# Work moved between VectorE, ScalarE and GpSimd in the prologue of a sparse attention kernel, with input loaded at once and selection spread past the projections

### Which function is being tuned?

```python
def attn(x, qkv_w, wo_w, iq_w, ik_w, iw_w):          # x: layernormed
    qkv = (x @ qkv_w.T).reshape(B, S, 3, 16, 8).transpose(2, 0, 3, 1, 4)
    Q, K, V = rope(qkv[0]), rope(qkv[1]), qkv[2]
    iq = (x @ iq_w.T).reshape(B, S, 4, 64); ik = x @ ik_w.T; iw = x @ iw_w.T
    dots = einsum('bthd,bsd->bths', iq, ik)
    index_scores = sum(relu(dots) * iw[..., None], axis=2)
    _, top_idx = top_k(where(causal, -1e9, index_scores), 64)
    bias = 0 where selected, -1e30 elsewhere
    logits = einsum('bhtd,bhsd->bhts', Q, K) / sqrt(8) + bias
    out = einsum('bhts,bhsd->bhtd', softmax(logits), V)
    return out.transpose(0, 2, 1, 3).reshape(B, S, D) @ wo_w.T

x = x + attn(layernorm(x), ...)
x = x + gelu(layernorm(x) @ w1 + b1) @ w2 + b2
```

### What was edited?

Normalising goes from VectorE (subtract and multiply) to ScalarE (scale and shift, the shift made on GpSimd with the inverse root). The subtraction that gives the rests goes from VectorE to GpSimd, and the fill of `k_op` from GpSimd to VectorE. The input of all eight pieces has a buffer of its own and is loaded at the start. Moments and inverse roots run two pieces ahead. The squared norms of the heads and their maxima are taken a turn later. Index scores and selection start in turn 1 rather than 2, and are planned over 1.25 times the turns: what lies past the end is done among and behind the small operations of the bound. The first two head groups are loaded in four halves, in turns 4 to 7, rather than all in turn 2.

```diff
--- before.py
+++ after.py
@@ -121,20 +122,25 @@
 SLOTS = 4
-FIRST = 2
+FIRST = 1
+HEADS_FROM = 4
+FIRST_END = 1.25
 def plan_first():
     slots = SLOTS * (GROUPS * B + 1 - FIRST)
-    start = windows(0.05, 0.90)
+    start = windows(0.05, FIRST_END)
     chunks_at = [[] for _ in range(slots)]
     for c, aim in enumerate(chunk_times(start, 0.0)):
         chunks_at[max(1, min(slots - 1, int(aim * slots + 1)))].append(c)
-    rounds_at = [[] for _ in range(slots)]
+    rounds_at = [[] for _ in range(slots + 1)]
     for p in range(PAIRS):
         for r in range(ROUNDS):
             when = start[p] + (start[p + 1] - start[p]) * r / ROUNDS
-            rounds_at[min(slots - 1, int(when * slots + 1))].append((p, r))
+            rounds_at[min(slots, int(when * slots + 1))].append((p, r))
     return chunks_at, rounds_at
@@ -351,14 +357,14 @@
                                         ALU.mult).then_inc(self.s_sel, 1)
-def load_head_group(sp, t, q_op, k_op, s_qk, b, hg):
+def load_head_group(sp, t, q_op, k_op, s_qk, b, hg, halves=(0, 1)):
     r = hg % 2
     rows = slice(32 * hg, 32 * hg + 32)
     q = t["q_parts"][b, :, rows, :].rearrange("p (d h) t -> d p (h t)", h=HL)
     k = t["k_parts"][b, :, rows, :].rearrange("p (d h) t -> d p (h t)", h=HL)
-    for e in range(2):
+    for e in halves:
         at = HALF * e
         for part, n in enumerate(Q_RUNS):
             q_dst = q_op[at:at + DK * n, r].rearrange("p h t -> p (h t)")
@@ -393,11 +399,12 @@
         peak2 = sb("peak2", [P, 2, HEADS], F32)
         peak_t = sb("peak_t", [HEADS, 2], F32)
         peak_product = sb("peak_product", [HEADS, 1], F32)
-        xs = sb("xs", [P, 2, NT, D], F32)
+        xs = sb("xs", [P, NA, NT, D], F32)
         stats = sb("stats", [P, NT, 6], F32)
-        mv = sb("mv", [P, NT, 2], F32)
-        var = sb("var", [P, NT], F32)
-        rstd = sb("rstd", [P, NT], F32)
+        mv = sb("mv", [P, 2, NT, 2], F32)
+        rstd = sb("rstd", [P, 2, NT], F32)
+        shift = sb("shift", [P, 2, NT], F32)
+        var = sb("var", [P, 2, NT], F32)
         xn = sb("xn", [P, NT, D], F32)
         xT = sb("xT", [P, 3, BANK], F32)
         by_cos = sb("by_cos", [P, 2, BANK], F32)
@@ -411,8 +418,9 @@
         s_w = sem("weights_loaded")
         s_id = sem("identity_loaded")
         s_tab = sem("tables_loaded")
-        s_x = [sem(f"x_loaded{h}") for h in range(2)]
+        s_x = [sem(f"x_loaded{n}") for n in range(NA)]
         s_pow = sem("power_filled")
+        s_root_ch = sem("inverse_root_chain")
         s_var = sem("variances_ready")
         s_rstd = sem("rstd_ready")
         s_xn = sem("xn_ready")
@@ -459,7 +467,7 @@
         @block.sync
         def _(sp):
             def load(n):
-                sp.dma_start(xs[:, n % 2], t["x"][n // 2, n % 2]).then_inc(s_x[n % 2], 16)
+                sp.dma_start(xs[:, n], t["x"][n // 2, n % 2]).then_inc(s_x[n], 16)
             def store(n, a):
                 cols = slice((n % 2) * BANK, (n % 2 + 1) * BANK)
@@ -483,11 +491,9 @@
             sp.dma_start(sin[:], t["sin"]).then_inc(s_tab, 16)
             sp.dma_start(head_of[:], t["head_of"]).then_inc(s_tab, 16)
             sp.dma_start(identb[:], t["identb"]).then_inc(s_tab, 16)
+            for n in range(2, NA):
+                load(n)
             for m in range(NA + 1):
-                if m + 2 < NA:
-                    sp.wait_ge(s_xn, m + 1)
-                    load(m + 2)
                 if m < NA:
                     store_index(m)
                 if m == NA - 1:
@@ -498,12 +504,13 @@
                 if m:
                     for a in (0, 1):
                         store(m - 1, a)
-                if m == FIRST:
-                    sp.wait_ge(s_st[0], 16 * 2 * FIRST)
+                if m == HEADS_FROM:
+                    sp.wait_ge(s_st[0], 16 * 2 * GROUPS)
                     sp.wait_ge(s_init, 2)
-                    load_head_group(sp, t, q_op, k_op, s_qk, 0, 0)
-                    load_head_group(sp, t, q_op, k_op, s_qk, 0, 1)
+                if HEADS_FROM <= m < HEADS_FROM + 4:
+                    hg, e = (m - HEADS_FROM) // 2, (m - HEADS_FROM) % 2
+                    load_head_group(sp, t, q_op, k_op, s_qk, 0, hg, (e,))
             sp.wait_ge(s_st[0], 16 * 2 * NA)
             sp.wait_ge(s_st[1], 16 * (NA - 2))
@@ -518,32 +525,18 @@
                         sel.select(dve, picks, 0, p, r)
             def moments(n):
-                x = xs[:, n % 2]
-                dve.wait_ge(s_x[n % 2], 16 * (n // 2) + 16)
+                x = xs[:, n]
+                dve.wait_ge(s_x[n], 16)
+                dve.wait_ge(s_var, n)
                 for j in range(NT):
                     chain.mark(nc.vector.bn_stats(stats[:, j], x[:, j]))
                 chain.wait()
+                if n >= 2:
+                    dve.wait_ge(s_rstd, n - 1)
                 for j in range(NT):
-                    chain.mark(nc.vector.bn_aggr(mv[:, j], stats[:, j]))
-                chain.wait()
-                nc.vector.tensor_scalar(var[:], mv[:, :, 1], EPS, None, ALU.add).then_inc(s_var, 1)
-            def normalise(n):
-                dve.wait_ge(s_rstd, n + 1)
-                if n:
-                    dve.wait_ge(s_t, n)
-                for j in range(NT):
-                    last = nc.vector.tensor_scalar(xn[:, j], xs[:, n % 2, j], mv[:, j, 0:1], rstd[:, j:j + 1],
-                                                   ALU.subtract, ALU.mult)
-                last.then_inc(s_xn, 1)
-            def rest_of(n, a):
-                if n:
-                    dve.wait_ge(s_lo, 2 * n)
-                dve.wait_ge(s_hi, 2 * n + a + 1)
-                nc.vector.tensor_tensor(rest[:, a], rot[:, a], parts[:, a, 0], ALU.subtract).then_inc(s_rest, 1)
+                    last = nc.vector.bn_aggr(mv[:, n % 2, j], stats[:, j])
+                last.then_inc(s_var, 1)
             def rope(n, a):
@@ -562,59 +555,75 @@
                 nc.vector.tensor_tensor(peak[:], ps[:, 3, 0:2 * NT * HEADS], peak[:], ALU.max).then_inc(s_peak, 1)
             chain.link(nc.vector.memset(peak[:], 0.0))
+            nc.vector.memset(q_op[:], 0.0).then_inc(s_init, 1)
             moments(0)
-            normalise(0)
+            moments(1)
             for m in range(NA + 1):
-                if m + 1 < NA:
-                    moments(m + 1)
-                if m == 0:
-                    nc.vector.memset(q_op[:], 0.0).then_inc(s_init, 1)
+                if m + 2 < NA:
+                    moments(m + 2)
                 fill(m, 0)
-                if m + 1 < NA:
-                    normalise(m + 1)
                 fill(m, 1)
+                if m >= 2:
+                    take_peaks(m - 2)
                 if m:
                     if m == 1:
+                        nc.vector.memset(k_op[:], 1.0).then_inc(s_init, 1)
                         dve.wait_ge(s_tab, 64)
                     rope(m - 1, 0)
                     rope(m - 1, 1)
                 fill(m, 2)
-                if m:
-                    rest_of(m - 1, 0)
-                    rest_of(m - 1, 1)
-                    take_peaks(m - 1)
                 fill(m, 3)
+            left = iter(FIRST_ROUNDS[-1])
+            def next_round():
+                for p, r in itertools.islice(left, 1):
+                    sel.select(dve, picks, 0, p, r)
+            chain.mark(nc.vector.memset(bound["row"][:], 0.0))
+            chain.link(nc.vector.memset(bound["value"][:, 1:2], 0.5))
+            next_round()
+            take_peaks(NA - 1)
             dve.wait_ge(s_peak, NA)
             nc.vector.tensor_reduce(peak2[:], peak[:].rearrange("p (a j h) -> p a h j", a=2, j=NT), AX.X,
                                     ALU.max).then_inc(s_pk, 1)
+            next_round()
             dve.wait_ge(s_pt, 1)
             chain.link(nc.vector.tensor_reduce(peak_t[:], ps[0:HEADS, 1, 0:2 * P].rearrange("h (a t) -> h a t", a=2),
                                                AX.X, ALU.max))
             nc.vector.tensor_tensor(peak_product[:], peak_t[:, 0:1], peak_t[:, 1:2], ALU.mult).then_inc(s_pk, 1)
-            chain.link(nc.vector.memset(bound["row"][:], 0.0))
-            chain.link(nc.vector.memset(bound["value"][:, 1:2], 0.5))
+            next_round()
             dve.wait_ge(s_hb, 1)
             nc.vector.tensor_reduce(bound["value"][:, 0:1], ps[0:1, 2, 0:HEADS], AX.X, ALU.max).then_inc(s_sqb, 1)
             dve.wait_ge(s_sqb, 1)
             chain.link(nc.vector.tensor_scalar(bound["exact"][:], bound["value"][:, 0:1],
                                                (SAFE / LOGIT_SCALE) ** 2, None, ALU.is_gt))
+            next_round()
             dve.wait_ge(s_root, 1)
             chain.link(nc.vector.tensor_scalar(bound["value"][:, 3:4], bound["value"][:, 2:3], -1.01, None, ALU.mult))
             chain.link(nc.vector.tensor_scalar(bound["row"][:], bound["row"][:], bound["value"][:, 3:4], None, ALU.add))
+            for p, r in left:
+                sel.select(dve, picks, 0, p, r)
```

(51 more changed lines are left out.)

### Where does the old version spend its time?

The page is one execution under the profiler, slowest core; times in us unless marked ns, Lnnn a source line. Parts: engine busy times, 40 slices in busy tenths (PEclk is TensorE's granted clock), DMA queues, the critical chain, the costliest instruction groups (busy, mean ns, idle before and its releaser), DMA issues. The chain is left out here.

```text
span 780.6 us, 16194 instructions
## 1 busy us (share of the span) xinstructions
PE 622.0 (80%) x6116; PEld 250.3 (32%) x6116; DVE 494.0 (63%) x1188; ACT 494.8 (63%) x748; POOL 312.1 (40%) x392
## 2 busy tenths in 40 slices
PE   4768658753288896888989988888998989859996
PEld 2333223321132222232322323322223223237774
DVE  6438498999428598555779968679996000033441
ACT  2467557531256686677778877878887898814442
POOL 4336536422559683668462677463000000010110
PEclk9889688885578999898999999999999999959999
DMA  4213622242100308122134230321335522021310
GB/s 126 67 42 105 168 79 95 81 125 78 42 2 1 83 2 138 35 73 58 52 72 123 52 82 8 103 58 37 73 82 113 131 70 50 2 79 51 88 55 28
DMA packets 32415, 54.81 MB, mean 70 GB/s; under 512 B 3248, under 2 KB 22608, under 8 KB 29264
## 3 DMA queue, kind: packets, MB, share of 16 engines
q1 hardware_dynamic: 31760, 51.66, 25.3%
q0 software_dynamic: 576, 2.10, 0.9%
HBM read 38.51 MB, written 15.20 MB: 69 GB/s over the span
## 5 line engine op out<-in xcount | busy, mean ns | idle before, releaser
L1148 ACT ACTIVATE probs<-ps_s 128x1024 f32<-128x1024 f32 (+3 forms) x352 | 268.5, 818 | 39.5 <-PE ps_s L1034 38.0
L343 DVE MAX8 best<-index 128x8 f32<-128x256 f32 (+7 forms) x256 | 180.5, 746 | 13.0 <-DVEq L201 13.0
L346 DVE MATCH_REPLACE8 index<-best,index 128x256 f32<-128x256 f32 (+7 forms) x256 | 188.1, 742 | 0.0
L1050 PE MATMUL ps_o<-probs,v_op 128*9 128x512 f32 (+3 forms) x1536 | 163.1, 498 | 7.4 <-ACT out_t L1155 5.4
L1030 PE MATMUL ps_s<-hidden_t,identb 64*64 64x512 bf16 (+3 forms) x1408 | 122.4, 346 | 31.1 <-ACT probs L1148 27.3
L263 PE MATMUL dots_ps<-idx 64*128 64x512 f32 (+3 forms) x384 | 97.6, 588 | 38.9 <-ACT relu L274 31.9
L1034 PE MATMUL ps_s<-q_op,k_op 51*64 51x512 bf16 (+3 forms) x1408 | 118.1, 332 | 0.0
L274 ACT ACTIVATE relu<-dots_ps 128x1024 f32<-128x1024 f32 (+3 forms) x96 | 78.0, 813 | 59.9 <-PE dots_ps L263 49.8
L322 POOL TENSOR_TENSOR index<-index,relu 128x512 f32<-128x512 f32 (+3 forms) x108 | 109.6, 1015 | 9.0
L1265 DVE RECIPROCAL recip<-ps_t 128x16 f32<-128x16 f32 x32 | 8.1, 254 | 137.0 <-PE ps_t L1065 128.5
L1030 PEld LDWEIGHTS ps_s<-hidden_t,identb 64*64 64x64 bf16 x1408 | 41.1, 106 | 149.0 <-ACT probs L1148 87.1
(11 more groups left out here) (93 smaller groups left out, 703.7 us busy)
## 6 DMA issues: line engine op xcount, KB each, us to landing
q_op<-q_parts SPq DMA_DIRECT2D x32, 192.0 KB
k_op<-k_parts SPq DMA_DIRECT2D x32, 192.0 KB
index_rows<-kept SPq DMA_DIRECT2D x6, 768.0 KB, 3.8
q_op<-q_parts SPq DMA_DIRECT2D x32, 128.0 KB
k_op<-k_parts SPq DMA_DIRECT2D x32, 128.0 KB
q_parts<-parts SPq DMA_DIRECT2D x8, 384.0 KB, 2.7
k_parts<-parts SPq DMA_DIRECT2D x8, 384.0 KB, 2.7
idx<-index_rows SPq DMA_DIRECT2D x6, 512.0 KB, 5.8
```

Source lines behind the costliest of these rows:

```text
L343: chain.mark(nc.vector.max(self.best[:, e], scores))
L346: chain.mark(nc.vector.match_replace(scores, self.best[:, e], scores, TAKEN))
L1050: last = nc.tensor.matmul(ps_o[VW * hl:VW * hl + DK + 1, t0 - BANK * g:BANK], v_op[:, b % 2, j, HL * hg + hl, :], probs[:, k % PB, hl, 0:w ...
L1148: nc.scalar.activation(probs[:, k % PB, 2 * p:2 * p + 2, 0:wd], pair_banks[(2 * k + p) % banks][:, :, 0:wd], ACT.Exp, scale=LOGIT_SCALE).t ...
```

### What were the times without the change?

| | before |
|---|---|
| median of three runs | 786.29 us |
| profiled execution | 782.42 us, span 780.6 us |
| PE busy | 622.0 us (80%) |
| VectorE busy | 494.0 us (63%) |
| ScalarE busy | 494.8 us (63%) |
| GpSimd busy | 312.1 us (40%) |
| granted clock | 0.908 |

### What was expected?

PE and VectorE, about 125 us each, were nearest to a bound in the prologue. 12 of start, eight turns of 16.5, 10, 18 of rounds and 4 of bound: 176 against 205 us; less 5 of the gain, 762 us, range 746 to 779.

### What happened to the run time?

Change in run time: -1.2%.

| | before | after |
|---|---|---|
| median of 12 runs each | 785.43 us (780.88 to 793.62) | 774.89 us (769.63 to 779.07) |
| ratio | | 0.9875 (95% interval 0.9842 to 0.9909) |
| profiled execution | 782.42 us, span 780.6 us | 778.94 us, span 777.1 us |
| VectorE busy | 494.0 us | 479.4 us |
| ScalarE busy | 494.8 us | 505.0 us |

The change is worth 1.25%, about 10 us, where 24 us were forecast. A profile is one execution: the one of after is at the upper end of its twelve, so that the two profiles stand only 3.5 us apart. 3.0 of that lie in the prologue: the attention's first instruction on VectorE starts at 206.47 us before and 203.50 us after, and what follows takes 574.1 and 573.6 us.

A forecast was written before the change was run, and what follows sets the result against it.

The forecast's parts named there:

- that the work lies on the path: Prologue, first 205 us: attention starts when VectorE finishes its last small operations, so what the prologue loses the end loses too.
- what the work costs elsewhere: Prologue: ScalarE gets about 13 us of normalising, GpSimd 19 us of rests less a fill of 7 us.
- the loads: Prologue: input no longer queued behind the head groups, which left VectorE without input for 10.3 us once.
- VectorE's relief: Prologue: 12.9 us normalising, 11.5 rests and 3.4 variance additions leave VectorE, about 28 us; one fill changes places with GpSimd's.
- the length of a turn: Prologue: eight turns of about 16.5 us, PE's 125 us over eight turns being 15.6, then a last one of about 10.
- 12 us of start: Prologue: the time ahead of the eight turns, put at 12 us in the sum.
- The 5 us that the forecast took off for handovers: Prologue: 5 us taken off the 29 us gain for handovers between five engines that run nearly full.
- PE's wait for squares as a gain: Prologue: PE no longer waits for squares, 40.2 us in six waits, although much of that is only slack against VectorE.
- the rounds at the end: End of prologue: four of the last eight selection rounds, about 4.4 us each, come behind the projections, some 18 us.
- 4 us of bound: End of prologue: the bound's small operations, put at 4 us in the sum.
- The strongest case for slower: Prologue: longer rotation chain on GpSimd and ScalarE makes every turn 22 us, 220 us in all, 801 us; slower: 0.05.

### Why was the prediction right in direction and wrong in size?

**The main cause.** The change made the kernel 10 us faster, not 24, because the turns of the prologue did not shrink to PE's share of work: from one piece's rope (VectorE's products with cosine and sine, for each of the eight pieces) to the next it took 19.0 us in the mean where the forecast had 16.5, and the last rope ended at 177.5 us where the forecast had the projections through at 154. What did gain is in the main the unblocked loads: they alone, on the kernel before, made it 0.9% faster (7 us), and everything else together adds 0.4%, with overlapping intervals. Within the whole change two more parts have a price: with normalising and rests, 24 us of work, put back on VectorE it lost 1.1% (8 to 9 us), and with the selection planned over 0.90 of the turns, as before, instead of 1.25 it lost 0.6% (4 to 5 us, intervals just overlapping). The three make about 20 us, twice what was measured, so they do not add up, and some part of the change takes back the other half. Which part that is stays open: the selection's start one turn earlier and the second fill on VectorE were not taken back alone.

**Right: that the work lies on the path.** The forecast said that what the prologue loses the end loses. In the two profiles the rest of the kernel took 574.1 and 573.6 us. That they are so close is in part luck: in eight profiles the same instructions behind the prologue took 572.1 to 581.6 us.

**Right: what the work costs elsewhere.** Normalising was put at 13 us on ScalarE and took 13.1; the rests were put at 19 us on GpSimd and took 18.2 (1159 ns each, 751 on VectorE). By the Trainium skill, GPSIMD Engine Reference, section 3.1 (Elementwise), a two-input add is about twice as slow there as on VectorE at 2048 elements; at 512 elements this trace has 1.5 times.

**Named, and given no term: the loads.** The forecast named the input that waited behind the loads of the head groups, 10.3 us of VectorE's time once, but its sum has no term for it. With that alone changed the kernel before took 779.0 us instead of 783.8, and VectorE's wait for input fell from 13.7 to 2.6 us.

**Wrong: VectorE's relief.** It was summed as 28 us, with a fill that "changes places". It does not: GpSimd's fill of 6.9 us came to VectorE and none went back. VectorE also became slower at its eight writes of the selection mask, 8.8 us together where they had taken 3.6. Its busy time fell by 14.6 us, half of the 28.

**Wrong: the length of a turn, the step that failed.** The sum had 12 us of start, eight turns of 16.5 us by PE's busy time and a last of 10: projections through at 154 us. The start was 12.3, but the last rope ended at 177.5. Turns took 16 to 22 us from rope to rope, 19.0 in the mean, in the profile of after, which also had its first rope 5 us later than another with the same instructions up to there. PE's busy time a turn (14.3 us in the one of 18.2) is a floor that the turns do not reach: each engine keeps its list's order, so in that turn ScalarE sits 2.9 us for the rotation and PE 3.9 us for ScalarE, and then PE runs four projection matmul instructions in 3.78 us, at a granted clock of 0.50, that took 1.98 us at a granted clock of 1.00 (at 20.7 us with the selection planned over 1.0). The last step, 16.2 us, is VectorE's, which works 15.8 of it. The 5 us that the forecast took off for handovers cover little of this: the prologue ended at 203.5 us in this profile where the forecast had about 181, and by the medians 13 us were missing. This is told as what the trace shows; no run removed the pacing. With index scores moved into ScalarE's gap one turn stayed at 18.2 us and the next fell from 18.2 to 14.9, but early ones grew, and the ropes took 132.4 us in all against 133.0. What would shorten the turns together stays open.

**Wrong: PE's wait for squares as a gain.** The forecast listed 40.2 us of it as taken away, though with the reserve that much was slack. It was all slack: with the norms put back in their own turn (35.0 us of wait again) the kernel took 771.4 us, no more than the 774.9 of the whole change, and PE's wait for relu fell from 24.2 to 5.0 us: between these two kernels one wait stands for most of the other. Against the kernel before it is not so, since PE waited 22.2 us for relu there too. What PE no longer idles ahead of 160 us (11 us) it idles behind it, at the end of the prologue (34.1 us instead of 24.6).

**Right: the rounds at the end, and how little they were weighed.** Four rounds of selection behind the projections were put at 18 us, with 4 us of bound; five rounds came behind the last piece's rope, and from that rope's end to the attention's start 26 us passed (30 from the rope's start), with VectorE busy 39.9 of the last 43 us and PE 8.9. The last rope came 23 us earlier than before and the prologue ended only 3 us earlier. It would be wrong to call the 20 us between them the cost of that choice: with the selection planned over 1.0 of the turns instead of 1.25 the end shrank by 12 us and the turns grew by 6 (769.8 us, 0.7% below, with overlapping intervals), and over 0.90 the kernel took 779.5 us, more than with 1.25. Work pulled forward is worth only the idle time that it finds.

**The strongest case for slower did not come.** The forecast's way to a slower kernel was a longer chain of rotation and split on GpSimd and ScalarE. It needed turns of 22 us; of the seven steps from rope to rope only one, of 22.1 us in the middle of the prologue, was that long.

### What carries over to other kernels?

Where several engines pass work round a loop in fixed order, the busy time of the busiest is a floor for a turn, not its length: take the step between two like instructions from the timeline, and count on what a moved instruction does to that step. A wait of one engine is a gain only if no other engine makes it sit as long a moment later; the test is to put the wait back alone. Split each profile into stages before comparing two: here the stage that nobody changed differed by up to 9.5 us. And look for one stall in a shared list first: unblocking one queue of loads alone gave 7 us, where this large change gave 10 in all.

### What did the runs show of the hardware?

PE's speed at the start differs between profiles. The first four projection instructions take about the double duration in all eight (3.75 us); in the profile of after, and in the one with the selection over 0.90, so does the next group of four, and in the other six it does not. PE's timeline of after:

```profile
23.51 3.78 PE L777 MATMUL psx<-xT,w 128*128 128x512 f32 x4 [0.67 <-ACT xT L634]
```

and with the selection planned over 1.0, where PE's instructions up to there are the same:

```profile
20.66 1.98 PE L777 MATMUL psx<-xT,w 128*128 128x512 f32 x4 [0.73 <-ACT xT L634]
```

The first rope came at 39.2 us in one and 34.2 in the other: 5 us that a single profile can have or not. The durations stand as 1.9 to 1, near the ratio of the two levels, 2.4 and 1.2 GHz, though the granted clock of 20 to 30 us reads 1.00 in the profile of after. The Trainium skill, TensorE: Matmul & The Clock Gate, Part 1 (The HAM clock gate), says that the number of slow matmuls at the start varies between runs of one kernel; these profiles, of kernels that differ only later, agree.

VectorE's mask writes slowed beside GpSimd. In the groups by form, before and then after:

```profile
L350 DVE TENSOR_SCALAR hidden<-index 128x768 bf16<-128x768 f32 x1 | 0.5, 546 | 0.0
```

```profile
L356 DVE TENSOR_SCALAR hidden<-index 128x768 bf16<-128x768 f32 x1 | 1.5, 1507 | 0.0
...
L356 DVE TENSOR_SCALAR hidden<-index 128x896 bf16<-128x896 f32 x1 | 0.6, 615 | 0.0
```

The slow one, at 148.5 us, ran while GpSimd made low parts (1.17 us each) and added index scores; the one of 896, at 201 us, ran with GpSimd idle and took 615 ns as before (614). The Trainium skill, SBUF — State Buffer, Who interferes with whom, says that a VectorE instruction in a two-port mode, such as a `tensor_scalar` can take, and one of GpSimd's share a pair of ports, which the first to issue holds for its whole instruction; the extra 1 us, about one instruction of GpSimd's, agrees.

A fill by VectorE goes by elements and not by bytes: 8192 zeros of bf16 written as 4096 words took 3.47 us, 8192 ones written as bf16 took 6.89 us. The Trainium skill, VectorE: DVE Perf Modes, Zero memsets can be issued as uint32, has the same rule, and the trace agrees.
